# Products that nothing reads in TensorE's idle stretches of a four-stage transformer kernel

**Profile.** One profiled execution on the slowest core, in us unless ns is written; L12 is line 12 of the kernel. 1 busy time (PEld: TensorE's weight loads), 2 busy tenths in 40 slices (PEclk: granted clock), 3 DMA queues, 4 the chain that ended last, 5 costly groups with the idle time before them and its releaser, 6 DMA issues. The chain is left out here.

```text
span 2001.4 us, 37718 instructions
## 1 busy us (share of the span) xinstructions
PE 1762.3 (88%) x11570; PEld 1339.4 (67%) x11570; DVE 1517.2 (76%) x3061; ACT 1146.6 (57%) x2941; POOL 1166.7 (58%) x1158
## 2 busy tenths in 40 slices
PE   3688877799999999994899999996789997799998
PEld 2355555588888888872677777775535555588886
DVE  5699978677887787767666766675769997677876
ACT  1366645555555555552677777775436666455554
POOL 4777736567776777655233333323768884667764
PEclk9699977799999999995999999998869997799999
DMA  5111100555556566430000000000000000222222
GB/s 126 47 45 46 48 17 14 129 137 136 146 143 144 129 145 146 128 83 8 5 5 5 5 5 5 1 1 1 0 1 1 0 1 17 72 79 64 82 66 69
DMA packets 99645, 115.22 MB, mean 58 GB/s; under 512 B 18064, under 2 KB 55120, under 8 KB 99504
## 3 DMA queue, kind: packets, MB, share of 16 engines
q1 hardware_dynamic: 96576, 112.14, 21.7%
q10 hardware_dynamic: 2928, 1.39, 0.3%
HBM read 101.82 MB, written 3.28 MB: 53 GB/s over the span
## 5 line engine op out<-in xcount | busy, mean ns | idle before, releaser
L76 POOL TENSOR_TENSOR b_moe_hid_low<-b_moe_hid,b_moe_hid_high 128x512 fp32r<-128x512 f32 x256 | 331.3, 1294 | 173.2 <-ACT b_moe_hid_high L1038 171.5
L1044 ACT ACTIVATE bank<-bank 128x512 f32<-128x512 f32 x384 | 223.5, 582 | 339.8 <-PE bank L83 339.8
L1744 POOL TENSOR_TENSOR XC<-XC,c_recip 128x480 f32<-128x480 f32 x128 | 126.8, 991 | 292.6 <-DVE c_recip L1911 292.6
L1069 DVE TENSOR_TENSOR b_moe_gu<-bank,XC 128x512 f32<-128x512 f32 x256 | 176.6, 690 | 115.7 <-PE bank L83 100.0
L76 POOL TENSOR_TENSOR e_moe_hid_low<-e_moe_hid,e_moe_hid_high 128x512 fp32r<-128x512 f32 x128 | 165.6, 1294 | 84.2 <-ACT e_moe_hid_high L1038 83.4
L1865 ACT ACTIVATE XC<-bank,c_shift 128x120 f32<-128x120 f32 x512 | 176.9, 364 | 21.2 <-DVE c_shift L1901 21.2
L71 DVE CAST c_ts_high<-bank 128x480 fp32r<-128x480 f32 x128 | 84.2, 658 | 135.0 <-PE bank L83 134.3
L1074 DVE TENSOR_TENSOR b_moe_hid<-bank,b_moe_gu 128x512 f32<-128x512 f32 x256 | 176.9, 691 | 9.3 <-POOL b_moe_hid_low L76 0.7
L1038 ACT ACTIVATE b_moe_hid_high<-b_moe_hid 128x512 fp32r<-128x512 f32 x256 | 160.0, 625 | 12.4 <-DVE b_moe_hid L1074 11.6
L1860 ACT ACTIVATE c_probT<-bank 120x512 f32<-120x512 f32 x128 | 76.6, 598 | 105.1 <-PE bank L1790 103.2
L1069 DVE TENSOR_TENSOR e_moe_gu<-bank,XC 128x512 f32<-128x512 f32 x128 | 88.4, 690 | 62.2 <-PE bank L83 51.0
(11 more groups left out here) (386 smaller groups left out, 5622.9 us busy)
## 6 DMA issues: line engine op xcount, KB each, us to landing
XC<-b_comb SPq DMA_DIRECT2D x256, 256.0 KB, 4.4
XC<-e_comb SPq DMA_DIRECT2D x64, 256.0 KB, 3.1
X<-in_x SPq DMA_DIRECT2D x4, 512.0 KB, 9.0
a_att_qs_high<-XC SPq DMA_DIRECT2D x32, 64.0 KB, 1.8
a_att_qs_low<-a_Q_low SPq DMA_DIRECT2D x32, 64.0 KB, 1.9
a_att_ks_high<-a_K_high SPq DMA_DIRECT2D x32, 64.0 KB, 1.9
a_att_ks_low<-a_K_low SPq DMA_DIRECT2D x32, 64.0 KB, 1.9
b_moe_w_gate<-in_b_wgT SPq DMA_DIRECT2D x8, 256.0 KB, 3.0
```

What stands on the lines that cost most here:

```text
L76: return eng.tensor_tensor(low.bitcast(F32R), x, high, ALU.subtract)
L1044: act.activation(gate_b[j % 4][:], gate_b[j % 4][:], ACT.Silu).then_inc(s_silu, 1)
L1069: dve.tensor_tensor(gu[j % 2][:], up_b[j % 2][:], comb[j // 2][:, (j % 2) // share, :], ALU.mult).then_inc(s_gu, 1)
L1744: pool.tensor_tensor(prob[r % 8], prob[r % 8], recip[:, r % 8, :].unsqueeze(2).broadcast_to([P, HG, NKV]), ALU.mult).then_inc(s_norm, 1)
```

**Starting point.**

- median of 3 runs: 2001.97 us
- profiled execution: 2003.22 us, span 2001.4 us
- mean granted TensorE clock: 0.928
- PE busy: 1762.3 us, 88% of the span, 11570 products
- DVE busy: 1517.2 us, 76%
- ACT busy: 1146.6 us, 57%
- POOL busy: 1166.7 us, 58%

**Task.**

```python
x = x + tanh(g_xattn[0]) * xattn0(layernorm(x), ctx, ...)   # 16 heads of 8
x = x + tanh(g_ffn[0])   * moe0(layernorm(x), ...)          # gate, group top 4, top 6 of 64, shared
x = x + tanh(g_xattn[1]) * xattn1(layernorm(x), ctx, ...)   # 16 heads of 64
x = x + tanh(g_ffn[1])   * mla_moe(layernorm(x), ...)       # latents, rope, causal softmax, top 2 of 8
```

**Patch.** A helper issues products of two constants, 128 columns by 512, into a bank of results that is written afresh before anything reads it, or isn't read any more. It is called at the fronts of stages, in the first three and the last four rounds of both small-head attentions, between the quads' turns of both routing blocks, in every step of the normalisation, and ahead of the four key steps of the second cross-attention. No other instruction is altered.

```diff
@@ -345,6 +345,12 @@
                 else:
                     i = act.activation(self.xs[u][:], self.banks[u][:], ACT.Copy, scale=self.gain[:, 0:1])
                 i.then_inc(self.s_xs, 1)
+
+        def keep_busy(pe, target, count):
+
+
+            for _ in range(count):
+                pe.matmul(target[:, 0:HG * P], ident16[:], causal16[:].rearrange("p h k -> p (h k)"), start=True, stop=True)
 
         def quads_ahead(eng, before, body, most=2):
 
@@ -513,10 +519,12 @@
 
                 @block.tensor
                 def _(pe):
+                    keep_busy(pe, out_b, 8)
                     if clamp:
                         pe.wait_ge(s_odd, 2)
                         pe.matmul(side_b[:, 0:1], ones[:], anyodd[:], start=True, stop=True).then_inc(s_oddsum, 1)
                         pe.wait_ge(s_limit, 1)
+                    keep_busy(pe, out_b, 12)
                     pe.wait_ge(s_clear, 2)
 
                     def score_phase(t, v, groups, bt, vt, turned):
@@ -557,6 +565,8 @@
                             wait(pe, s_expB, t - 2)
                         if has(t) or has(t - 2):
                             score_phase(t, v, (0, 1), t - 2, (v - 2) % 4, (2, 3)).then_inc(s_first, 1)
+                        if isinstance(t, int) and t < 3:
+                            keep_busy(pe, out_b, 4)
                         if has(t - 2):
                             pe.wait_ge(s_inA, t - 1)
                             pe.wait_ge(s_mrow, t - 1)
@@ -599,6 +611,9 @@
                                     i = pe.matmul(out_b[32 * j:32 * j + 32, g * P:(g + 1) * P], vh[1 - u][:, HG * g + j, :],
                                                   probT[1 - u][:, g, j * P:(j + 1) * P], start=True, stop=True)
                             i.then_inc(s_pv, 1)
+                        if isinstance(t, int) and t > NB:
+                            pe.wait_ge(s_max, 2 * NB)
+                            keep_busy(pe, bank[0], 5)
                     over_rounds(pe, body)
 
                 @block.scalar
@@ -797,6 +812,7 @@
                     wait(pe, s_qcopy, q - 1)
                     pe.matmul(q_b[u][:], small["a_wq"][:], norm.xs[u][:], start=True, stop=True).then_inc(norm.s_used, 1)
                 quads_ahead(pe, lambda: norm.turn(pe, 0, 0), body, 1)
+                keep_busy(pe, bank[0], 16)
 
             @block.scalar
             def _(act):
@@ -1345,9 +1361,11 @@
                                              comb[q][:].rearrange("p j e -> p (j e)")[:, k * P:(k + 1) * P], ident[:])
                         i.then_inc(s_ct, 1)
 
+                    keep_busy(pe, bank[6], 20)
                     for t in range(NQ + 1):
                         if t < NQ:
                             turn(t)
+                            keep_busy(pe, bank[6], 2)
                         if 0 <= t - 1 < NQ:
                             logits_of(t - 1)
                     if shared is not None:
@@ -1591,6 +1609,7 @@
                         for j in range(4):
                             i = pe.transpose(turn_b[q % 2][:, j * P:(j + 1) * P], XC[:, 4 * q + j, :], ident[:])
                         i.then_inc(s_turned, 1)
+                    keep_busy(pe, bank[4], 6)
 
             @block.gpsimd
             def _(pool):
@@ -1822,7 +1841,10 @@
                         t = pe.transpose(y_b[:, j * P:(j + 1) * P], ysum[:, j * P:(j + 1) * P], ident[:])
                     t.then_inc(s_yturn, 1)
 
+                keep_busy(pe, turn_b, 12)
                 for n in range(FIRST, LAST):
+                    if n < 0:
+                        keep_busy(pe, turn_b, 5)
                     keys(n)
                     if 0 <= n < SLOTS:
                         scores(n)
@@ -2040,8 +2062,11 @@
                     pe.matmul(bank[4 + k][:], wrot_low[:, k, :].bitcast(F32R), lat[u][:].bitcast(F32R),
                               start=False, stop=True).then_inc(s_rot, 1)
 
+                keep_busy(pe, bank[7], 34)
                 turn(0)
+                keep_busy(pe, bank[7], 4)
                 down(0)
+                keep_busy(pe, bank[7], 8)
                 pe.wait_ge(s_wl, 1)
                 for q in range(NQ):
                     u = q % 2
```

**After the run.** About level: a run takes 0.36% less time than it did.

Over 8 runs of each the changed kernel takes 1994.24 us (1991.99 to 1995.51) and the kernel before 2001.6 us (1997.37 to 2004.42): a ratio of 0.9964, with a 95% interval from 0.9955 to 0.9974. It is faster by about 7 us. Times here are medians; a ratio is worked out from all runs and can differ from that of the two medians by up to 0.0006.

The account below looks back on a forecast made before the run. Outside the expert layers TensorE was not taken as the bound, but its chain part grows at low clock; terms of 15 to 20 us, less a third, gave 11 us: 1991 us, 8 times in 10 between 1981 and 2000.

Parts of the forecast that it names:

- the third taken off: Whole sum: a third off the 15 to 20 us, for stretches where the clock falls and late fillers, leaving 11 us.
- The causal attention: Fourth stage's turned attention, with its mask products: a clock held at 1.00 saves about 5 us.
- The first attention: First attention's run-in: 8 score phases save 0.4 to 0.6 us each, about 4 us.
- The second cross-attention: Third stage's run-in: four key steps at 0.6 us and some four slots at 0.8 us, about 5 us.
- some four slots: Third stage, counted besides its four key steps: some four slots save 0.8 us each at full clock.
- The normalisation: Normalisation: VectorE is busy for 21 of 25 us, so a faster PE gives only 1 to 2 us.
- the way to a slower kernel: Clock stays at half, four fillers take 1.7 us in a 1.3 us wait: about 2015 us; slower 0.10.
- The routing blocks: Routing blocks: VectorE is busy for 21 of 25 us, so a faster PE gives 1 to 2 us in each.

**Why the prediction was right in sum and wrong in its parts.**

The prediction was 1991 us, from 11 us of gain, with 1981 to 2000 us as its range; the kernel takes 1994.24 us and gains 7.4 us. The direction and the mechanism were right: products that nothing reads hold the clock up, and that shortens a stage where TensorE's part stands in the chain. That the total came so close owes something to luck. The terms added up to 15 to 20 us, twice the gain or more, and the third taken off for falls of the clock and late products was a guess that no row gave; one term was too small, others were worth nothing, and some losses were not in the sum.

The main cause is the run-in of the causal attention, its first rounds, in which TensorE's work is not dense yet: TensorE's clock stands at 1.00 there where it stood at 0.50, TensorE's part of the chain of each half round (a block's score products for half of the heads, then VectorE's maximum of them) becomes shorter, and the run-in gains 6.9 us. With only that attention's added products the kernel takes 1995.67 us against 2002.47 us, ratio 0.9972 (0.9962 to 0.9982). With all but those the clock is 0.50 there for 37.6 us again, the run-in gains nothing, and the kernel takes 1998.62 us.

The mechanism as the rows show it: VectorE's row maxima in the causal attention's run-in, in the kernel before and then in the kernel after; start, length, engine, line, names, and the idle time before with what ended it.

```profile
1457.74 1.23 DVE L658 TENSOR_REDUCE dt_negmax<-bank 128x8 f32<-128x1024 f32 x1 [2.71 <-PE bank L532]
...
1461.74 1.22 DVE L658 TENSOR_REDUCE dt_negmax<-bank 128x8 f32<-128x1024 f32 x1 [1.61 <-PE bank L532]
...
1465.69 1.22 DVE L658 TENSOR_REDUCE dt_negmax<-bank 128x8 f32<-128x1024 f32 x1 [2.73 <-PE bank L538]
```

```profile
1454.87 1.22 DVE L673 TENSOR_REDUCE dt_negmax<-bank 128x8 f32<-128x1024 f32 x1 [1.60 <-PE bank L540]
...
1457.77 1.22 DVE L673 TENSOR_REDUCE dt_negmax<-bank 128x8 f32<-128x1024 f32 x1 [0.46 <-PE bank L540]
...
1460.61 1.23 DVE L673 TENSOR_REDUCE dt_negmax<-bank 128x8 f32<-128x1024 f32 x1 [1.62 <-PE bank L546]
```

The maxima last 1.22 us in both and wait for a product of TensorE in both. They follow each other by 4.00 and 3.95 us before, by 2.90 and 2.84 us after.

The terms of the sum, one by one:

- **The causal attention, 5 us predicted, 6.9 us measured.** The prediction had 0.6 us a half round from stages without mask products and raised the term a little for them. A half round saves 1.1 us: its chain holds eight products of 512 columns, two of them masks, all of them shrink, and from the first of them to VectorE's maximum it is 1.53 us instead of 2.63 us.
- **The first attention, 4 us predicted, 2.5 to 3.4 us measured** between 70 and 110 us in the changed kernel (3.0 us) and the three experiments that keep its added products; a kernel without them was 0.9 us ahead there too. In two of those four profiles the clock then fell once, at 120.5 and 121.9 us, among dense rounds without added products, and 1.9 and 2.4 us of it were lost by 134 us. In the two others it did not.
- **The second cross-attention, 5 us predicted, nothing measured.** This is the step that failed. The prediction counted four key steps and "some four slots" at a full clock; the added products stop before the first slot, where TensorE still waits 1.3 to 1.5 us. The key steps won 4.3 us; then the clock fell and the slots, 4.08 us each instead of 2.88 us, gave 4.6 us back. Four more unread products in each of the first five slots hold the clock, and that kernel takes 1990.91 us, ratio 0.9942 (0.993 to 0.9955) against 0.9964 (0.9955 to 0.9974) for the change as it was made.
- **The normalisation, 1 to 2 us of gain predicted, 1.7 to 2.6 us of loss measured** in the three kernels with its added products, 0.0 in the four without. The clock falls to half as it begins, six added products take 2.45 us, and the next quad's transposes stand behind them. The prediction had this as the way to a slower kernel, an added product of 0.43 us at half clock that ends after the wait it stands in, but only for a clock that stays down everywhere; it happens in one stage while the sum is a gain.
- **The routing blocks, 1 to 2 us each predicted, nothing that can be told from zero.** The clock rose from 0.50 to 0.86 between 275 and 300 us, VectorE is busy for 18 to 21 of 25 us from 275 to 325 us before and after, and the stretch from 283 to 411 us changed by -0.3 to +1.5 us in the kernels that have these products, by -0.3 to -1.7 us in those without. In the second routing block and its experts, from 1676 us to the end, the changes are -1.1 to +2.5 us with them and +0.2 to +0.6 us without. The prediction itself said that VectorE is busy there for most of the time, and by these numbers the term should have been zero.
- **What the sum did not hold:** the causal attention's last rounds cost 1.0 us in each of the four kernels measured with added products there, and nothing in the three without. Five added products in each of these rounds take about 1.1 us of TensorE's order, with the next round's work behind them. Between 245 and 283 us, where the first attention's last rounds and the routing's front have them too, the four kernels with them are 1.0 to 2.0 us behind the three without. The projections ahead of that attention gained 0.8 to 2.1 us.

The prediction did not say which products carry the clock into a run-in. In the causal attention it is not those at the front: with these 20 alone the run-in gained 0.6 us, because the clock fell again in the second half round, and the kernel took 1999.78 us against 2001.53 us. With the 24 of the first three rounds alone it gained 5.8 us, because they raise the clock themselves, after one half round of 4.08 us at half clock, and the kernel took 1994.61 us: within the intervals as fast as with all 372.

Not all of these 24 help. VectorE's maxima around the third round of the changed kernel:

```profile
1463.60 1.22 DVE L673 TENSOR_REDUCE dt_negmax<-bank 128x8 f32<-128x1024 f32 x1
...
1467.62 1.23 DVE L673 TENSOR_REDUCE dt_negmax<-bank 128x8 f32<-128x1024 f32 x1 [1.67 <-PE bank L546]
...
1471.74 1.23 DVE L673 TENSOR_REDUCE dt_negmax<-bank 128x8 f32<-128x1024 f32 x1 [1.47 <-PE bank L546]
...
1474.65 1.22 DVE L673 TENSOR_REDUCE dt_negmax<-bank 128x8 f32<-128x1024 f32 x1 [0.54 <-PE bank L546]
```

The third round's two half rounds take 4.02 and 4.12 us although the clock is 1.00; the next, where none are added, takes 2.91 us. Four unread products stand there in each, from 1463.41 to 1464.37 us and from 1467.50 to 1468.47 us, ahead of the one (L554) that ScalarE's exponentials wait for, and the next half round waits for those. By these lengths the two half rounds lose about 1.9 us. That is an estimate: no kernel was made without these eight products, and whether the clock would hold is not shown.

In the second cross-attention of the changed kernel the clock fell at 950.0 us, where TensorE waited 1.53 and 1.32 us between groups of products. The Trainium skill says in "TensorE: Matmul & The Clock Gate", under "A second HAM failure mode: psum-queue depth-cycling", that frequent short idles between groups of products make the clock swing between its two levels. The trace agrees in that the clock fell among such waits; here it was one fall of 20.5 us and no swinging to and fro. The same page of the Trainium skill says in Part 1, on the clock gate, that the clock is set by how busy the engine has recently been. The trace agrees: products that nothing reads held it at 1.00 from 902.2 to 950.0 us, where in the kernel before it had been at 0.50 from 908.4 to 959.6 us.

What stays open is why single short falls of the clock come at different moments in the same code, as at 120.5 us in one profile and not in another; no kernel was made for that.

**What to carry to other kernels.**

A slow clock costs only where TensorE's link is in the chain that sets the pace, so compare the distance between two rounds, not the clock, before and after. Here unread products were worth their place inside the waits of a stage's first rounds, until real work fills them; at the front of the one stage where that was tried alone they were worth 0.6 us, and where they ended a few rounds early, what they had won was given back. Each one also stands in the engine's order: where the next real product is ready before they end, at half clock or at full, they are a delay, as in the normalisation, in the third round and in the last rounds.

**What the runs showed of the hardware.**

- The clock can stay down for long while TensorE is busy most of the time: in the second cross-attention's slots of the changed kernel it stayed at 1.2 GHz from 950.0 to 970.5 us, with PE busy for 22.26 of the 25 us from 950.
- The same code without added products does not meet the same clock each time. In the slots of the second cross-attention it rose at 959.6 us in the kernel before and at 966.7 us in the one whose only added products come later, in the causal attention's first rounds; in that stretch the two run the same code, and the second profile lost 3.3 us against the first. Runs of the kernel before lie between 1997 and 2006 us.
- Four products of 512 columns put off the next work by 1.68 us at half clock (from 1451.02 to 1452.70 us, with the causal attention's first rounds alone) and by 0.87 us at full clock (from 1458.00 us in the same profile), 0.42 and 0.22 us each.
